# Graph-attention layer, edge pairs: the transposes of the next pair move ahead of all four projections of this pair

## Chip, cores and metric

One core of a Trainium2 chip runs the whole program, a kernel written instruction by instruction for the five engines (TensorE, VectorE, ScalarE, GpSimd, SyncE), which run side by side and meet at semaphores. The metric is the device time of one execution in microseconds; the median of several runs counts.

## What is computed

A node table `x` of 50,000 rows of 256 floats is normalised and passed through a ReLU; on the result runs a graph-attention layer with 12,500 edges and 8 heads, followed by a normalisation, a feed-forward block of width 1024, a second normalisation and the residual. The part that matters here is what every edge needs:

```
h = relu(layernorm(x))
x_src, x_dst = h @ W_src.T, h @ W_dst.T
alpha = leaky_relu(sum(x_src[src] * a_s) + sum(x_dst[dst] * a_d))   # per edge and head
a = softmax of alpha over the edges of one dst, times the edge weight
out = segment_sum(x_src[src] * a, dst)
```

So for each edge two rows of `x` are fetched (the source's and the destination's), normalised and multiplied with the projection weights.

## The kernel before

The work has two large stages, one after the other: the edges (the first 570 us or so, of which 41 to 419 us are the edge pairs spoken of here), then the nodes in 98 groups of 512 rows.

The edges are padded to 98 chunks of 128. Two chunks make a pair, and there are 49 pairs (`NPAIR`). A pair is four tiles of 128 rows: two tiles of destination rows, two of source rows. The loop over the pairs is written out in full, each engine with its own function `pair(j)`, so an engine's instructions stand in exactly the order of the Python code, and each starts only when the one ahead of it has started and its semaphores are there. The steps of one pair, with the line on which each is issued:

- GpSimd, `gather` (L653): four indirect DMAs fetch the pair's rows into one of four buffers of `xb` (`XB = 4`); tile t waits for the ReLU of tile t four pairs back. In every third pair one indirect DMA of the index bookkeeping (`place`, L663) follows.
- VectorE, `front_stats` (L377, L381): mean and variance of the four tiles, three pairs ahead of the projections.
- ScalarE, `front_root` (L391), then VectorE, `front_rstd` (L398 to L409): scale and shift, for two pairs at a time, in the even steps.
- ScalarE, `front_relu` (L417): four ReLUs write the pair's `h`.
- TensorE, `front_turn` (L426): eight 128x128 transposes of `h` into the PSUM tile `ps_t`, of which there is one; it waits for all four ReLUs, and for the pair before to have left `ps_t`.
- ScalarE, `front_hi` (L435): two copies of `ps_t` rounded into `zt_hi`; VectorE, `front_lo` (L442): two subtractions that leave the remainder in `zt_lo`, the last readers of `ps_t`.
- TensorE, `front_project` (L459): 12 matmuls of 288 columns for the two destination tiles into `ps_x`, then 12 of 272 columns for the two source tiles into `ps_f` or `ps_a`; the first waits for `zt_lo` of its pair. Each of the four tiles ends with an increment of `xs_done`.
- ScalarE: after two tiles, the copy of the destination projections (L803) and of their scores (L804); after four, that of the source scores (L807).
- VectorE, `message` (L1005): weighs the source projections and subtracts the copied ones; SyncE stores the result.

In step j TensorE now issues the projections of tiles 0 and 1 of pair j, the transposes of pair j+1, and the projections of tiles 2 and 3. ScalarE issues the copies L803 and L804, `front_hi` of pair j+1, `front_root` in even steps, the copy L807, and the ReLUs of pair j+2. In the traces most SBUF tiles of this stage are parts of one tensor and are called `arena`.

Of the kernel before, what the change touches and what calls it, by code (L numbers as in the profile page):

```python
# [36 lines left out]
TG = 4  # L37
# [44 lines left out]
def wait_count(eng, sem, count):  # L82

    if not (isinstance(count, int) and count <= 0):
        eng.wait_ge(sem, count)
# [32 lines left out]
def build(nc, x, ends_cols, next_cols, type_cols, weight_cols, dst_line, w_src_t, w_dst_t,  # L118
          att_src, att_dst, bias, g1, b1, g2, b2, g1_cols, b1_cols, w1_t, ffn_b1_cols, w2_t, ffn_b2, out):
    NROWS, D = x.shape  # L120
# [6 lines left out]
    NPAIR = NCH // 2  # L127
# [4 lines left out]
    SC = 2 * HEADS  # L132
    WV = D + 2 * SC
# [23 lines left out]
    with ExitStack() as ctx:  # L157
# [40 lines left out]
        def part(dims, dt=None):  # L198

            n = int(np.prod(dims))  # L200
            a = arena[:, used[0]:used[0] + n]
            used[0] += n
            assert used[0] <= ARENA
            if dt is not None:
                a = a.bitcast(dt)
            if len(dims) == 2:
                a = a.rearrange("p (a b) -> p a b", a=dims[0])
            if len(dims) == 3:
                a = a.rearrange("p (a b c) -> p a b c", a=dims[0], b=dims[1])
            return a  # L210
# [29 lines left out]
        src_sc, dst_sc = part([NCH, SC]), part([NCH, 2 * SC])  # L240
        msg_out = part([MB, 2, D])
        base = part([4, D])
# [50 lines left out]
        def pb(name):  # L293
            return ctx.enter_context(nc.psum_tensor(name, [P, 2, 512], F32))
        ps_t, ps_x, ps_f, ps_a = pb("ps_t"), pb("ps_x"), pb("ps_f"), pb("ps_a")
# [87 lines left out]
        def front_slots(q):  # L383

            return min(2, NPAIR - 2 * q), slice(2 * (q % 2), 2 * (q % 2) + min(2, NPAIR - 2 * q))

        def front_root(eng, q):

            pairs, at = front_slots(q)
            eng.wait_ge(x_stats, TG * (2 * q + pairs))  # L390
            eng.activation(root[:, at, :], mv[:, at, :, 1], ACT.Sqrt, bias=eps[:, :], scale=1.0).then_inc(x_root, 1)  # L391
# [20 lines left out]
        def front_relu(eng, f):  # L412

            eng.wait_ge(x_scaled, f.n // 2 + 1)
            wait_count(eng, xt_turned, KC * (f.n - 1))
            for t in range(TG):
                eng.activation(h[:, f.par, t, :], xb[:, f.off % XB, t, :], ACT.Relu,  # L417
                               bias=shift[:, f.off % 4, t:t + 1], scale=rstd[:, f.off % 4, t:t + 1]).then_inc(h_ready, 1)

        def front_turn(eng, f):  # L420

            eng.wait_ge(h_ready, TG * f.n + TG)
            wait_count(eng, xt_lo, KC * f.n)
            for k in range(KC):
                for t in range(TG):
                    ins = eng.transpose(ps_t[:, k, t * P:(t + 1) * P], h[:, f.par, t, k * P:(k + 1) * P],  # L426
                                        ident[:, :])
                ins.then_inc(xt_turned, 1)

        def front_hi(eng, f):  # L430

            wait_count(eng, xs_done, TG * (f.n - 1))
            for k in range(KC):
                eng.wait_ge(xt_turned, KC * f.n + k + 1)
                eng.copy(zt[0][:, f.par, k, :], ps_t[:, k, :]).then_inc(xt_hi, 1)  # L435
# [9 lines left out]
        def front_project(eng, f, t, c1):  # L445

            if t == 0:
                eng.wait_ge(xt_lo, KC * f.n + KC)
            if t < 2:
                wait_count(eng, xs_out, 2 * (f.n - 1) + 1)  # L450
                to = ps_x[:, t, 0:c1]
            else:
                wait_count(eng, msg_made, 2 * (f.n - 2) + t - 1)
                wait_count(eng, xs_out, 2 * (f.n - 1))
                to = (ps_f if f.par == 0 else ps_a)[:, t - 2, 0:c1]
            n = 0
            for k in range(KC):
                for a, b in ((0, 0), (0, 1), (1, 0)):
                    ins = eng.matmul(to, zt[a][:, f.par, k, t * P:(t + 1) * P],  # L459
                                     proj[b][:, k, 0:c1], start=(n == 0), stop=(n == 3 * KC - 1))  # L460
                    n += 1
            ins.then_inc(xs_done, 1)
# [311 lines left out]
        def _(act):  # L774
# [13 lines left out]
            def ffn_hi():  # L788
                act.wait_ge(setup_step, 16 + KC + 1 + D // SQ)
                for k in range(KC):  # L790
                    act.copy(lift[0][:, k, :], w_lift[:, k, :]).then_inc(proj_hi_ready, 1)
                for k in range(KC):
                    act.copy(ffn1[0][:, k, :], w1[:, k, :]).then_inc(proj_hi_ready, 1)
                act.copy(ffn2[0][:, :, :], w2).then_inc(proj_hi_ready, 1)

            def pair(j):
                src = ps_f if j.par == 0 else ps_a
                for t in range(TG):
                    if j.exists(NPAIR):
                        if t == 1:  # L800
                            act.wait_ge(xs_done, TG * j.n + 2)
                            wait_count(act, msg_made, 2 * (j.n - 1))
                            act.copy(base[:, 2 * j.par:2 * j.par + 2, :], ps_x[:, :, 0:D])  # L803
                            act.copy(dst_sc[:, 2 * j.n:2 * j.n + 2, :], ps_x[:, :, D:WV]).then_inc(xs_out, 1)  # L804
                        if t == 3:
                            act.wait_ge(xs_done, TG * j.n + TG)
                            act.copy(src_sc[:, 2 * j.n:2 * j.n + 2, :], src[:, :, D:D + SC]).then_inc(xs_out, 1)  # L807
                    if t == 1 and (j + 1).exists(NPAIR):
                        front_hi(act, j + 1)
                    if t == 1 and j.n % 2 == 0 and (j + 2).exists(NPAIR):  # L810
                        front_root(act, j.n // 2 + 1)
                if (j + 2).exists(NPAIR):
                    front_relu(act, j + 2)
                if j.n == 2:
                    ffn_hi()
            steps(act, pair, -2, NPAIR, *PAIR_LOOP)


# [570 lines left out]
        def _(pe):  # L1389
# [11 lines left out]
            def pair(j):  # L1401
                if j.n == 1:
                    pe.wait_ge(hidden_made, 1)
                for t in range(TG):
                    if j.exists(NPAIR):
                        front_project(pe, j, t, WV if t < 2 else D + SC)
                    if t == 1 and (j + 1).exists(NPAIR):
                        front_turn(pe, j + 1)
            pe.wait_ge(bounds_step, 1)
            for n, at in enumerate((1, P, 0)):  # L1410
                ins = pe.transpose(ps_x[:, 0, n * NCH:(n + 1) * NCH], line_f[0:NCH, at:at + 1].to_broadcast([NCH, P]), ident[0:NCH, 0:NCH])
# [1 line left out]
            pe.wait_ge(weights_split, 2 * KC)  # L1413
            pe.wait_ge(bounds_step, 2)
            steps(pe, pair, -1, NPAIR, *PAIR_LOOP)

            pe.wait_ge(alpha_ready, 1)
# [186 lines left out]
```

## Time and profile before

| | us |
|---|---|
| median of 3 runs | 3088.92 |
| lowest and highest of them | 3086.07, 3097.81 |
| the profiled execution, its own time | 3081.08 |
| its span on the profile | 3079.3 |
| edge pairs, from the first projection to the end of the last | 378.1 |

A profile row names the line, the engine, the operation and the tiles; the time in brackets, or behind the bar in a table of groups, is what the engine stood idle just before, with what ended that. PE is TensorE, DVE VectorE, ACT ScalarE, POOL GpSimd. PEclk is the share of TensorE's full clock that was granted. The ends of matmuls are modelled from their starts. A releaser called "remote" or "issue" is one that the records do not tell.

### The profile page before, as it was taken

To read this page: it belongs to the slowest core of one execution; us is meant where nothing else is said; L and a number is where in the kernel's file an instruction comes from. 1 tells how busy PE (TensorE), PEld (TensorE's weight loads), DVE (VectorE), ACT (ScalarE), POOL (GpSimd) and SP (SyncE) were. 2 spreads that over 40 slices of the span, in tenths; PEclk is the share of its full clock that TensorE was granted. 3 is DMA by queue.
4 is the path that set the end of the run, shared out by engine and by line. 5 is a ranking of instruction groups with operands and counts; after the bars stand their busy time and mean duration, and the time that the engine had idled before them with its cause. 6 is when DMAs were issued, how large, how long until landed. Compare 5 with 4: busy or idle time off the path is not lost.

```text
span 3079.3 us, 55241 instructions
## 1 busy us (share of the span) xinstructions
PE 2828.1 (92%) x18391; PEld 2571.4 (84%) x18391; DVE 2303.5 (75%) x6041; ACT 1802.0 (59%) x3180; POOL 2205.9 (72%) x1689
## 2 busy tenths in 40 slices
PE   4666637699999999999999999999999999999998
PEld 4666635589999999999999999999999999999998
DVE  5655577477777777777777777777777777777776
ACT  4555536356666666666666666666666666666664
POOL 5545546577777777777777777777777777777773
PEclk9888869799999999999999999999999999999999
DMA  6434358455555555555555555555555555555551
GB/s 150 105 95 101 101 121 229 122 129 150 145 145 147 147 146 150 150 145 144 144 144 146 149 145 144 148 147 145 144 144 144 145 146 147 149 146 146 145 138 63
DMA packets 596929, 430.65 MB, mean 140 GB/s; under 512 B 430522, under 2 KB 533472, under 8 KB 596645
## 3 DMA queue, kind: packets, MB, share of 16 engines
q1 hardware_dynamic: 563908, 348.13, 39.3%
q0 software_dynamic: 31616, 77.93, 14.0%
q8 instruction: 148, 2.42, 0.3%
q14 instruction: 137, 1.11, 0.1%
q10 hardware_dynamic: 1120, 1.05, 0.1%
HBM read 247.76 MB, written 179.26 MB: 139 GB/s over the span
## 4 chain that ended last, share of the span: by engine, by line
PE 79%; POOL 1%; DMA 0%; DVE 0%; ACT 0%; issue 0%; SPq 0%; DVEq 0%; POOLq 0%; ACTq 0%
PE ps_f L1472 35%; PE ps_x L1511 9%; PE ps_t L1487 6%; PE ps_t L1489 6%; PE ps_a L1487 6%; PE ps_a L1489 6%; PE ps_t L1488 6%; PE ps_a L1488 6%; POOL arena L696 0%; DMA arena<-z_rows 0%; ACT arena L870 0%; POOL arena L714 0%; DMA arena<-sums,node_rows 0%; DMA z_rows<-arena 0%; POOL zt_lo L734 0%
## 5 line engine op out<-in xcount | busy, mean ns | idle before, releaser
L850 ACT ACTIVATE act_hi<-ps_f,hidden_bias 128x512 fp32r<-128x512 f32 x784 | 537.2, 685 | 924.4 <-PE ps_f L1472 924.3
L1332 DVE TENSOR_TENSOR act_lo<-ps_f,act_hi 128x512 fp32r<-128x512 f32 x784 | 539.7, 688 | 470.1 <-ACT ps_f L851 446.2
L1472 PE MATMUL ps_f<-zt_hi,ffn_hi 128*128 128x512 f32 x1568 | 618.3, 394 | 6.1 <-DVE act_lo L1332 4.7
L1472 PE MATMUL ps_f<-zt_hi,ffn_lo 128*128 128x512 f32 x1568 | 620.2, 396 | 0.0
L1472 PE MATMUL ps_f<-zt_lo,ffn_hi 128*128 128x512 f32 x1568 | 617.8, 394 | 0.0
L851 ACT ACTIVATE ps_f<-ps_f,hidden_bias 128x512 f32<-128x512 f32 x784 | 509.9, 650 | 0.0
L696 POOL DMA_INDIRECT arena<-sums,node_rows x391 | 403.8, 1033 | 112.2 <-issue 97.7
L1487 PE MATMUL ps_a<-ffn_hi,act_hi 128*128 128x256 f32 x1568 | 439.8, 280 | 0.0
L1489 PE MATMUL ps_a<-ffn_hi,act_lo 128*128 128x256 f32 x1568 | 439.1, 280 | 0.0
L1487 PE MATMUL ps_t<-ffn_hi,act_hi 128*128 128x256 f32 x1560 | 438.0, 281 | 0.0
L1488 PE MATMUL ps_a<-ffn_lo,act_hi 128*128 128x256 f32 x1568 | 437.9, 279 | 0.0
L1489 PE MATMUL ps_t<-ffn_hi,act_lo 128*128 128x256 f32 x1560 | 437.2, 280 | 0.0
L1488 PE MATMUL ps_t<-ffn_lo,act_hi 128*128 128x256 f32 x1560 | 436.0, 280 | 0.0
L1472 PEld LDWEIGHTS ps_f<-zt_hi,ffn_lo 128*128 128x128 f32 x1568 | 293.8, 187 | 71.6
L1472 PEld LDWEIGHTS ps_f<-zt_hi,ffn_hi 128*128 128x128 f32 x1568 | 294.4, 188 | 43.5 <-DVE act_lo L1332 5.3
L1472 PEld LDWEIGHTS ps_f<-zt_lo,ffn_hi 128*128 128x128 f32 x1568 | 294.4, 188 | 36.1
L653 POOL DMA_INDIRECT xb<-in_x,arena x196 | 189.4, 966 | 168.1 <-ACT h L417 122.0
L1488 PEld LDWEIGHTS ps_a<-ffn_lo,act_hi 128*128 128x128 f32 x1568 | 294.0, 187 | 18.4
L1487 PEld LDWEIGHTS ps_a<-ffn_hi,act_hi 128*128 128x128 f32 x1568 | 293.9, 187 | 18.1
L1487 PEld LDWEIGHTS ps_t<-ffn_hi,act_hi 128*128 128x128 f32 x1560 | 293.2, 188 | 18.0 <-issue 0.2
L1488 PEld LDWEIGHTS ps_t<-ffn_lo,act_hi 128*128 128x128 f32 x1560 | 292.8, 188 | 18.2
L1489 PEld LDWEIGHTS ps_a<-ffn_hi,act_lo 128*128 128x128 f32 x1568 | 295.2, 188 | 0.0
(243 smaller groups left out, 6744.5 us busy)
## 6 DMA issues: line engine op xcount, KB each, us to landing
xb<-in_x SPq DMA_DIRECT2D x97, 512.0 KB, 5.1
z_rows<-arena SPq DMA_DIRECT2D x97, 512.0 KB
arena<-z_rows SPq DMA_DIRECT2D x388, 128.0 KB
out<-arena SPq DMA_DIRECT2D x97, 512.0 KB, 4.3
h_rows<-h SPq DMA_DIRECT2D x96, 512.0 KB
arena<-h_rows SPq DMA_DIRECT2D x384, 128.0 KB, 3.6
msgs<-arena SPq DMA_DIRECT2D x49, 256.0 KB
arena<-msgs SPq DMA_DIRECT2D x49, 256.0 KB
```

The lines of the kernel that those rows point to most:

```text
L653: pool.indirect_dma_start(xb[:, b, t, :], None, x, bass.IndirectOffsetOnAxis(ap=at, axis=0)).then_inc(gathered[b], 16)
L696: pool.indirect_dma_start(rec[:, g.par, t, :], None, sums, bass.IndirectOffsetOnAxis(ap=at, axis=0)).then_inc(rec_in[g.par], 16)
L850: act.activation(act_hi[:, m % AB, :], ps_f[:, m % 2, :], ACT.Gelu, bias=hidden_bias[:, m:m + 1]).then_inc(act_hi_ready, 1)
L851: act.activation(ps_f[:, m % 2, :], ps_f[:, m % 2, :], ACT.Gelu, bias=hidden_bias[:, m:m + 1]).then_inc(act_f_ready, 1)
L1332: dve.tensor_tensor(act_lo[:, m % AB, :], ps_f[:, m % 2, :], act_hi[:, m % AB, :].bitcast(F32), ALU.subtract).then_inc(act_lo_ready, 1)
L1472: ins = pe.matmul(ps_f[:, m % 2, 0:cols], ffn1[a][:, k, m * P:(m + 1) * P], zt[b][:, i.par, k, 0:cols], start=(j == 0), stop=(j == 3 * KC ...
L1487: pe.matmul(to, act_hi[:, m % AB, cols], ffn2[0][:, m, :], start=(m == 0 and t % 2 == 0), stop=False, skip_group_check=True)
L1488: pe.matmul(to, act_hi[:, m % AB, cols], ffn2[1][:, m, :], start=False, stop=False, skip_group_check=True)
L1489: ins = pe.matmul(to, act_lo[:, m % AB, cols], ffn2[0][:, m, :], start=False, stop=(m == MF - 1), skip_group_check=True)
L1511: ins = pe.matmul(to, xt[b][:, k, t * P:(t + 1) * P], lift[c][:, k, :], start=(j == 0 and t % 2 == 0), stop=(j == 3 * KC - 1), skip_group_ ...
```

## The change

In step j TensorE issues the eight transposes of pair j+1 first, and then all four projections of pair j. ScalarE issues `front_hi` of pair j+1 first, then the copies L803 and L804, `front_root` in even steps, the copy L807 and the ReLUs of pair j+2. Nothing is added or left out; the waits stay with their instructions.

```diff
@@ ScalarE, pair(j)
-                for t in range(TG):
-                    if j.exists(NPAIR):
-                        if t == 1:
-                            act.wait_ge(xs_done, TG * j.n + 2)
-                            wait_count(act, msg_made, 2 * (j.n - 1))
-                            act.copy(base[...], ps_x[:, :, 0:D])
-                            act.copy(dst_sc[...], ps_x[:, :, D:WV]).then_inc(xs_out, 1)
-                        if t == 3:
-                            act.wait_ge(xs_done, TG * j.n + TG)
-                            act.copy(src_sc[...], src[:, :, D:D + SC]).then_inc(xs_out, 1)
-                    if t == 1 and (j + 1).exists(NPAIR):
-                        front_hi(act, j + 1)
-                    if t == 1 and j.n % 2 == 0 and (j + 2).exists(NPAIR):
-                        front_root(act, j.n // 2 + 1)
+                if (j + 1).exists(NPAIR):
+                    front_hi(act, j + 1)
+                if j.exists(NPAIR):
+                    act.wait_ge(xs_done, TG * j.n + 2)
+                    wait_count(act, msg_made, 2 * (j.n - 1))
+                    act.copy(base[...], ps_x[:, :, 0:D])
+                    act.copy(dst_sc[...], ps_x[:, :, D:WV]).then_inc(xs_out, 1)
+                if j.n % 2 == 0 and (j + 2).exists(NPAIR):
+                    front_root(act, j.n // 2 + 1)
+                if j.exists(NPAIR):
+                    act.wait_ge(xs_done, TG * j.n + TG)
+                    act.copy(src_sc[...], src[:, :, D:D + SC]).then_inc(xs_out, 1)
                 if (j + 2).exists(NPAIR):
                     front_relu(act, j + 2)
@@ TensorE, pair(j)
-                for t in range(TG):
-                    if j.exists(NPAIR):
+                if (j + 1).exists(NPAIR):
+                    front_turn(pe, j + 1)
+                if j.exists(NPAIR):
+                    for t in range(TG):
                         front_project(pe, j, t, WV if t < 2 else D + SC)
-                    if t == 1 and (j + 1).exists(NPAIR):
-                        front_turn(pe, j + 1)
```

## Rows read from the trace of the kernel before

**Rows 1.** Windows view, the stage of the edge pairs: busy us of each engine, granted clock, DMA share, GB/s.
```profile
41.10:419.20 378.10, 256.98 (x1560) 238.99 (x1560) 224.70 (x792) 197.19 (x462) 195.02 (x203) 0.84 0.44 101
```

**Rows 2.** Timeline, GpSimd, after the edge work.
```profile
567.46 1.02 POOL L764 DMA_INDIRECT sums<-arena  x1 [15.80 <-DVE arena L1384]
```

**Rows 3.** Waits in the stage of the edge pairs: us in total, times, longest.
```profile
PE ps_x L459 <- DVE zt_lo L442: 98.5, 28, 9.4
DVE zt_lo L442 <- ACT zt_hi L435: 94.0, 24, 6.3
...
PE ps_t L426 <- ACT h L417: 23.8, 22, 2.4
```

**Rows 4.** Groups of instructions in that stage: count | busy, mean ns | idle before, releasers.
```profile
L653 POOL DMA_INDIRECT xb<-in_x,arena x176 | 169.8, 965 | 161.6 <-ACT h L417 122.0 <-issue 39.6
...
L803 ACT COPY arena<-ps_x 128x512 f32<-128x512 f32 x49 | 28.5, 582 | 88.8 <-remote 45.2 <-PE ps_f L459 19.0 <-PE ps_x L459 9.9
```

**Rows 5.** Timeline, TensorE, a late pair: start, duration, what, [idle before <-releaser].
```profile
403.95 0.29 PE L459 MATMUL ps_a<-proj_hi,zt_lo 128*128 128x272 f32 x1
404.30 0.40 PE L459 MATMUL ps_x<-proj_hi,zt_hi 128*128 128x288 f32 x1
...
406.49 1.09 PE L426 MATMUL ps_t<-ident,h 128*128 128x128 f32 x8 [0.34 <-ACT h L417]
407.34 0.37 PE L459 MATMUL ps_f<-proj_hi,zt_hi 128*128 128x272 f32 x1
...
408.80 0.29 PE L459 MATMUL ps_f<-proj_hi,zt_lo 128*128 128x272 f32 x1
```

**Rows 6.** Timeline, ScalarE, the same pair.
```profile
404.28 0.19 ACT L807 COPY arena<-ps_a 128x32 f32<-128x32 f32 x1 [0.91 <-PE ps_a L459]
404.36 2.08 ACT L417 ACTIVATE h<-xb,shift,rstd 128x256 f32<-128x256 f32 x4
406.34 0.57 ACT L803 COPY arena<-ps_x 128x512 f32<-128x512 f32 x1
...
408.20 0.31 ACT L391 ACTIVATE root<-mv,eps 128x4 f32<-128x4 f32 x1
```

**Rows 7.** Timeline, all engines, one mid-stage pair and the start of the next.
```profile
275.46 1.01 POOL L663 DMA_INDIRECT row_of<-arena  x1 [0.30 <-issue]
...
275.54 0.40 PE L459 MATMUL ps_x<-proj_hi,zt_hi 128*128 128x288 f32 x1 [1.22 <-DVE zt_lo L442]
...
277.23 1.03 PE L426 MATMUL ps_t<-ident,h 128*128 128x128 f32 x8
...
280.55 0.95 POOL L653 DMA_INDIRECT xb<-in_x,arena  x1 [0.30 <-issue]
282.59 0.59 ACT L803 COPY arena<-ps_x 128x512 f32<-128x512 f32 x1 [5.69 <-remote]
...
285.27 0.19 DVE L398 RECIPROCAL root<-root 128x8 f32<-128x8 f32 x1
...
285.41 0.61 PE L459 MATMUL ps_x<-proj_hi,zt_hi 128*128 128x288 f32 x1 [5.64 <-DVE zt_lo L442]
...
286.10 0.17 DVE L409 SCALAR_TENSOR_TENSOR shift<-mv,rstd 128x8 f32<-128x8 f32 x1
...
287.17 0.94 POOL L653 DMA_INDIRECT xb<-in_x,arena  x1 [5.67 <-ACT h L417]
...
288.45 1.66 PE L426 MATMUL ps_t<-ident,h 128*128 128x128 f32 x8
...
289.86 0.37 PE L459 MATMUL ps_a<-proj_hi,zt_hi 128*128 128x272 f32 x1
```

**Rows 8.** Timeline, TensorE, after a gap.
```profile
183.79 1.94 PE L426 MATMUL ps_t<-ident,h 128*128 128x128 f32 x8 [1.95 <-ACT h L417]
```

**Rows 9.** Windows view, before and after the end of that gap.
```profile
177.10:183.80 6.70, 4.57 (x35) 4.02 (x33) 3.64 (x13) 3.88 (x10) 4.81 (x5) 1.00 0.34 106
183.90:187.20 3.30, 3.30 (x16) 3.30 (x17) 0.54 (x5) 0.00 (x0) 2.69 (x3) 0.50 1.04 79
```

More of the change, by code:

```diff
@@ L797, in pair @@
                 src = ps_f if j.par == 0 else ps_a
-                for t in range(TG):
-                    if j.exists(NPAIR):
-                        if t == 1:
-                            act.wait_ge(xs_done, TG * j.n + 2)
-                            wait_count(act, msg_made, 2 * (j.n - 1))
-                            act.copy(base[:, 2 * j.par:2 * j.par + 2, :], ps_x[:, :, 0:D])
-                            act.copy(dst_sc[:, 2 * j.n:2 * j.n + 2, :], ps_x[:, :, D:WV]).then_inc(xs_out, 1)
-                        if t == 3:
-                            act.wait_ge(xs_done, TG * j.n + TG)
-                            act.copy(src_sc[:, 2 * j.n:2 * j.n + 2, :], src[:, :, D:D + SC]).then_inc(xs_out, 1)
-                    if t == 1 and (j + 1).exists(NPAIR):
-                        front_hi(act, j + 1)
-                    if t == 1 and j.n % 2 == 0 and (j + 2).exists(NPAIR):
-                        front_root(act, j.n // 2 + 1)
+                if (j + 1).exists(NPAIR):
[3 more added lines that the diff above has]
+                    wait_count(act, msg_made, 2 * (j.n - 1))
+                    act.copy(base[:, 2 * j.par:2 * j.par + 2, :], ps_x[:, :, 0:D])
+                    act.copy(dst_sc[:, 2 * j.n:2 * j.n + 2, :], ps_x[:, :, D:WV]).then_inc(xs_out, 1)
+                if j.n % 2 == 0 and (j + 2).exists(NPAIR):
+                    front_root(act, j.n // 2 + 1)
+                if j.exists(NPAIR):
+                    act.wait_ge(xs_done, TG * j.n + TG)
+                    act.copy(src_sc[:, 2 * j.n:2 * j.n + 2, :], src[:, :, D:D + SC]).then_inc(xs_out, 1)
                 if (j + 2).exists(NPAIR):
```

## The prediction

> **What bounds the kernel now.** I began with the stage that the change touches and asked whether its length reaches the end. The windows view over the 49 edge pairs [rows 1] gives 378.1 us, 7.72 us a pair. Behind it GpSimd's last scatter of the edge sums starts only when VectorE's last edge result is there, after an idle time of 15.80 us [rows 2], and the node stage begins behind that. So a microsecond more or less in the pairs is one at the end; a gain of more than about 16 us should be checked against GpSimd's own list there, but that list starts when the pairs' gathers end, so it moves with them.
>
> In the stage no engine is full: TensorE is busy 257.0 of 378.1 us, VectorE 224.7, ScalarE 197.2, GpSimd 195.0, the DMA engines 44% [rows 1]. It is bound by a ring of waits. TensorE's projections waited 98.5 us for VectorE's remainder `zt_lo`, that waited 94.0 us for ScalarE's `zt_hi` [rows 3], and GpSimd's gathers waited 122.0 us for the ReLUs [rows 4].
>
> The timeline shows two kinds of pair. In a late pair, when the gathers are over, ScalarE follows TensorE at once: the last matmul starts at 403.95 and takes 0.29, the copy L807 starts at 404.28, the ReLUs at 404.36, the transposes at 406.49 [rows 5, 6]. In the middle of the stage the second destination tile's last matmul must have ended by about 277.4, just as the transposes started at 277.23, yet the copy L803 starts at 282.59 after 5.69 us of idle, released by "remote" [rows 7]. GpSimd has meanwhile issued five indirect DMAs in a row, from 275.46 to 281.5. TensorE's news reached ScalarE 5 us late; such waits of L803 make 45.2 us [rows 4]. I can't see what holds the news; I see that it happens late in an unbroken run of GpSimd's DMAs, and mostly in the second of two pairs. The long gap then lets the clock fall: the next pair's first 12 matmuls take 3.04 us (285.41 to 288.45) and its transposes 1.41 (to 289.86) [rows 7]; at full clock the same take 1.69 (275.54 to 277.23) [rows 7] and 0.85 (406.49 to 407.34) [rows 5].
>
> By the Trainium skill (Perfetto Trace Analysis, Tensor Engine Instruction) a matmul's end in the trace is computed from its size, and the semaphore goes out only when PSUM has acknowledged the bytes. The late pair agrees (0.04 us behind the end), the middle one shows what such an end can hide (5 us); taken by the ends alone the loop below would cost 0.1 us a pair less.
>
> **Today's pair as a sum.** At full clock TensorE needs 0.85 (transposes) + 1.69 (12 matmuls) + 1.75 (the other 12: 407.34 to 408.80 + 0.29) = 4.29 us [rows 5, 7]. It was busy 257.0 / 49 = 5.24, so the low clock costs 0.95; it was idle 121.1 / 49 = 2.47. Together 7.71.
>
> **The change, part by part.**
>
> *Half removed from the path.* The chain transposes, `zt_hi`, `zt_lo` now has all four projections as cover (3.44 us at full clock), not two (1.75). `zt_lo` is needed only by the next step's transposes, which must find `ps_t` free. The 98.5 us of waits for it go. ScalarE's `zt_hi`, first in its list, is ready about 2 us behind the start of the transposes; the copy L803 can't start before 0.85 + 1.69 = 2.5 us, so the copy isn't held up: cost nothing. VectorE's remainder has a whole pair of slack.
>
> *What is late next: the ReLUs.* The transposes of pair j+1 need all four ReLUs, which ScalarE issues at the end of step j-1, behind L807, and that waits for the fourth projection. Now two projections of step j lie between, and hide most of it: the transposes waited 23.8 us in all [rows 3], 0.34 in the late pair [rows 5]. After the change nothing lies between. TensorE ends step j-1; 0.04 later L807 starts, 0.08 later the ReLUs, which take 2.08, and 0.05 later the transposes start: 404.24 to 406.49, 2.25 us of idle in each pair [rows 5, 6]. Behind the waiting transposes all four projections stand in TensorE's list; for them wait L803, L807, VectorE's message and SyncE's store.
>
> *Every other pair waits longer.* In even steps the ReLUs need VectorE's scale and shift, whose root ScalarE issues behind L803 and L804. L803 starts 0.04 behind the second tile's end; the root about 0.6 later, 0.31 long [rows 6]; VectorE's five small operations take 1.00 (285.27 to 286.27) [rows 7]. So these ReLUs start 2.0 us behind the second projection's end. The fourth ends 1.6 behind it (1.75 less the 0.15 by which a matmul's end overlaps the next one's start), and L807 lets the others start 0.12 later, at 1.7: 0.3 more, idle 2.55. Mean 2.40, almost exactly the 2.47 of now, but in every pair instead of 5 us in every second.
>
> *The gathers.* The moved steps issue no DMA. GpSimd needs four times 1.25 us and in every third pair 1.3 more, 5.4 us a pair; below the loop, so no bound. Its runs become evenly spread with 1 to 3 us between them. The late news, worth 45.2 / 49 = 0.92 a pair today, should mostly go, as its runs are no longer joined: I take 0.1, bounds 0 [rows 5, 6] and 0.92 [rows 4].
>
> *The clock.* Behind gaps of about 2 us it fell: the transposes at 183.79 stood behind 1.95 us of idle [rows 8], and the granted clock is 1.00 before and 0.50 behind it [rows 9]; the four other gaps of 1.95 to 2.4 us between projections and transposes in the stage end the same way, and none of up to 1.4 us does. The new gaps are 2.25 and 2.55, but the work between them is longer (4.29 against 1.69), so some will not do it. A fall at the start of a pair costs 0.56 + 1.35 = 1.91. The bounds are 0 and all of the pair at low clock, 0.56 + 1.35 + 1.35 = 3.26. I take three pairs in four: 1.43, against 0.95 now, when only about every second pair has a long gap.
>
> **The sum.** 4.29 + 2.40 + 1.43 + 0.10 = 8.22 against 7.71: +0.5 us a pair, 49 pairs, +25 us. On the profiled execution 3081 becomes 3106. That execution stands 8 us under the median of the runs and 5 under their lowest, so for the median I predict 3089 + 25 = 3114 us.
>
> **Rivals.**
>
> *The clock holds (faster).* 4.29 + 2.40 + 0.1 = 6.8 a pair, -45 us: 3044. For it: gaps of 1.2 us did no harm, and 4.3 us of unbroken work stand between the gaps. Against it: five of five gaps of 2 us. It decides for a gain above 15 us if low clock and late news cost together less than 0.7 a pair.
>
> *The same.* If the late news belongs to the gathers' traffic and not to joined runs, or if the clock loses about as much as today, one loss is traded for the other: 7.4 to 8.0 a pair, 3074 to 3104, middle 3089. For it: idle 2.40 against 2.47.
>
> *The clock falls in every pair and stays low into its second half.* 4.29 + 2.40 + 2.6 + 0.1 = 9.4, +82 us: 3171. For it: any late news lengthens the gap, and five of five. Against: a low clock fills more of the pair with work, and today it rose again within one pair. [...]
>
> **Chances.** The forecast, +10 to +50, 0.47; the clock holds 0.18; the same 0.22; low throughout 0.13. About 0.5% (15 us) is what a measurement of this kernel tells from no change; a tenth of the forecast's cases lie under it. So faster 0.18, same 0.27, slower 0.55. The range leaves out the best of the gains and the worst of the last rival: 7.1 to 9.2 a pair, 3059 to 3162; the forecast's own is 3099 to 3139.
>
> **What would show it.** The waits of the projections for `zt_lo` should shrink from 98.5 us to a few, those of the transposes for the ReLUs rise from 23.8 to 110 or more; L803's "remote" waits should nearly go; GpSimd's runs should be separate; TensorE's busy time in the stage should be 270 us or more (under 230 would mean that the clock held); idle near 120. I am wrong if the granted clock of the stage is above today's 0.84, or if the news stays late although the runs are apart.

## The result, and the profile after

The changed kernel takes 3102.18 us in the median of 17 runs (3089.67 to 3118.47), the kernel before, run beside it, 3086.07 us (17 runs). The ratio is 1.0054, with an interval of 1.0038 to 1.0070: about 17 us slower, just over the 15 us that the prediction took as the least that can be told from no change. The profiled execution has a span of 3108.5 us, 29.2 more than before, so it lies on the long side of its runs, as the one before lay on the short side.

Windows view of the changed kernel, from the first projection to the end of the last (the columns of [rows 1]), and under it the waits in the same stretch:

```profile
44.77:429.80 385.03, 240.87 (x1554) 230.46 (x1552) 225.78 (x784) 199.27 (x460) 194.36 (x201) 0.89 0.39 99
```

```profile
PE ps_t L426 <- ACT h L417: 141.4, 46, 5.9
POOL xb L653 <- ACT h L417: 133.7, 85, 3.9
...
ACT arena L803 <- PE ps_x L459: 42.3, 30, 2.3
...
ACT arena L809 <- remote: 18.7, 10, 3.6
```

The pairs take 385.0 us, 6.9 more than before [rows 1]. TensorE's waits for `zt_lo`, 98.5 us before [rows 3], are gone; its transposes wait 141.4 us for the ReLUs instead of 23.8. But TensorE was busy for 16 us less than before, at a granted clock of 0.89 instead of 0.84, and the label "remote" stands at the copy out of the fourth projection (now L809) where L803 had it [rows 4].

A label tells only part of the late news. I also counted the starts themselves: how long behind the projection's modelled end and behind ScalarE's own coming free, whichever is later, a copy begins. By this count L803 was more than 0.15 us late in 17 of the 49 pairs before, 72.0 us together, and in 23 pairs of the changed kernel, 19.0 us together. In the changed kernel 27 of the second projections ended inside a run of GpSimd's indirect DMAs (less than 0.8 us between two), and 21 of these copies were late; of the 22 others 2 were.

The timeline of all engines in one pair, with GpSimd's run of five DMAs:

```profile
203.67 0.95 POOL L653 DMA_INDIRECT xb<-in_x,arena  x1 [2.59 <-ACT h L417]
204.91 1.09 PE L426 MATMUL ps_t<-ident,h 128*128 128x128 f32 x8 [3.10 <-ACT h L417]
...
207.30 0.29 PE L459 MATMUL ps_x<-proj_hi,zt_lo 128*128 128x288 f32 x1
207.43 0.95 POOL L653 DMA_INDIRECT xb<-in_x,arena  x1 [0.30 <-issue]
...
208.68 1.01 POOL L663 DMA_INDIRECT row_of<-arena  x1 [0.31 <-issue]
208.80 0.29 PE L459 MATMUL ps_f<-proj_hi,zt_lo 128*128 128x272 f32 x1
209.35 0.59 ACT L803 COPY arena<-ps_x 128x512 f32<-128x512 f32 x1 [2.62 <-PE ps_f L459]
209.83 0.22 ACT L804 COPY arena<-ps_x 128x64 f32<-128x64 f32 x1
209.94 0.31 ACT L391 ACTIVATE root<-mv,eps 128x8 f32<-128x8 f32 x1
210.90 0.19 ACT L809 COPY arena<-ps_f 128x32 f32<-128x32 f32 x1 [0.65 <-remote]
211.32 2.07 ACT L417 ACTIVATE h<-xb,shift,rstd 128x256 f32<-128x256 f32 x4 [0.24 <-DVE shift L409]
...
213.45 1.97 PE L426 MATMUL ps_t<-ident,h 128*128 128x128 f32 x8 [4.37 <-ACT h L417]
```

The destination projections end at 207.59, but L803 starts at 209.35; the fourth projection ends at 209.09, but L809 starts at 210.90, 0.65 of that after ScalarE had come free. Root, scale and ReLUs follow, and the gap in front of the transposes is 4.37 us where the prediction had 2.55. TensorE's clock falls over that gap from its upper level (2.4 GHz) to the lower (1.2 GHz); windows view, columns as in [rows 9], before the gap and behind it:

```profile
203.00:209.00 6.00, 4.09 (x32) 3.96 (x32) 3.85 (x12) 2.93 (x6) 4.11 (x5) 1.00 0.35 112
213.45:215.40 1.95, 1.95 (x9) 1.95 (x10) 0.43 (x5) 0.59 (x1) 1.32 (x2) 0.50 0.82 88
```

Beyond the pairs there are two more places. One is the start. The timeline of the changed kernel, GpSimd, TensorE and ScalarE:

```profile
30.09 0.95 POOL L653 DMA_INDIRECT xb<-in_x,arena  x1 [0.30 <-issue]
...
31.28 1.94 PE L426 MATMUL ps_t<-ident,h 128*128 128x128 f32 x8 [2.77 <-issue]
...
36.34 1.02 POOL L663 DMA_INDIRECT row_of<-arena  x1 [0.30 <-issue]
39.78 0.59 ACT L435 CAST zt_hi<-ps_t 128x512 fp32r<-128x512 f32 x1 [8.64 <-remote]
```

The first transposes end at 33.22, and ScalarE learns of them at 39.78, after GpSimd's unbroken run has ended at 37.36. In the kernel before, the second of these copies came as late:

```profile
39.76 0.58 ACT L435 CAST zt_hi<-ps_t 128x512 fp32r<-128x512 f32 x1 [6.42 <-remote]
```

The first projection starts 3.7 us later than before because the second pair's transposes now stand ahead of it. The other place is the sums stage behind the pairs, where GpSimd places the rest of the row indices (L663) while the other engines sum the edges. The timeline of its start, TensorE, ScalarE and VectorE:

```profile
481.39 1.86 PE L1495 MATMUL ps_t<-ident,h 128*128 128x128 f32 x8
483.09 0.38 PE L1442 MATMUL ps_f<-ident,arena 128*128 128x128 f32 x2
...
491.67 0.59 ACT L859 CAST xt_hi<-ps_t 128x512 fp32r<-128x512 f32 x1 [8.10 <-issue]
...
500.77 0.59 ACT L859 CAST xt_hi<-ps_t 128x512 fp32r<-128x512 f32 x1 [8.51 <-remote]
504.27 0.63 ACT L839 ACTIVATE arena<-ps_f,arena 128x128 f32<-128x128 f32 x2 [2.91 <-remote]
...
505.70 0.69 DVE L1230 TENSOR_TENSOR arena<-ps_a,rows 128x512 f32<-128x512 f32 x1 [17.74 <-remote]
```

Transposes that end at 483.25 are copied at 491.67 and 500.77, and all stand still until 505.70. GpSimd's L663 DMAs ran through this stretch one behind the other with 0.30 us between them. GpSimd's last scatter, at 567.46 before [rows 2]:

```profile
596.80 1.02 POOL L764 DMA_INDIRECT sums<-arena  x1 [18.96 <-DVE arena L1382]
```

It is 29.3 us later: 3.7 from the start, 6.9 from the pairs, 18.7 from the sums. Behind it nothing changed (2511.7 us to the end, 2511.8 before). The wait of 17.7 us in the sums is one event of one execution; the medians differ by less, so it is likely not in all runs.

### The profile page after: what moved, and what is told of

The parts are those of the page before. It is cut to its first block, busy times and chain, and to the rows that moved or that the text cites. A ratio compares the mean times of both kernels' runs of the same rounds, so it can differ in the third digit from the quotient of the medians.

```text
span 3108.5 us, 55241 instructions
## 1 busy us (share of the span) xinstructions
PE 2815.3 (91%) x18391; PEld 2568.3 (83%) x18391; DVE 2307.9 (74%) x6041; ACT 1808.8 (58%) x3180; POOL 2209.4 (71%) x1689
## 3 DMA queue, kind: packets, MB, share of 16 engines
q8 instruction: 148, 2.42, 0.3%
q10 hardware_dynamic: 1120, 1.05, 0.1%
## 4 chain that ended last, share of the span: by engine, by line
PE 79%; POOL 1%; DVE 1%; DMA 0%; ACT 0%; issue 0%; SPq 0%; DVEq 0%; POOLq 0%; ACTq 0%
PE ps_f L1470 35%; PE ps_x L1509 9%; PE ps_t L1487 6%; PE ps_t L1486 6%; PE ps_a L1487 6%; PE ps_t L1485 6%; PE ps_a L1486 6%; PE ps_a L1485 6%; POOL arena L696 0%; ACT arena L868 0%; DMA arena<-z_rows 0%; POOL arena L714 0%; DMA z_rows<-arena 0%; DMA arena<-sums,node_rows 0%; POOL arena L702 0%
```

## The experiments

Every kernel below was timed beside the kernel before on the same chip; a ratio is to that. "Pairs" is the stretch from the first projection to the last in the profiled execution.

**1. ScalarE's half alone.** The kernel before, with ScalarE's half of the diff; TensorE keeps its order.

```diff
-  if t == 1: copies L803, L804;  front_hi;  front_root     # then, at t == 3, L807; ReLUs
+  front_hi;  copies L803, L804;  front_root;  L807;  ReLUs
```

> Only ScalarE's half of the change: zt_hi of the next pair stands ahead of the copies L803 and L804, TensorE keeps its old order. By the theory that the pairs are bound by the ring last projection, L807, ReLUs, transposes, and that the ReLUs stay where they were, nothing much happens: 3085 us within 12 of the kernel before, the copies about 1 us later in each pair. By the rival that putting zt_hi first is what costs (the copies free ps_x late for the next projections) it takes most of the changed kernel's loss: 3095 or more.

3068.45 us, 15 less than the kernel before, ratio 0.9967 (0.9930 to 1.0003); pairs 359.9 us. Waits in the stage:

```profile
PE ps_x L459 <- DVE zt_lo L442: 70.2, 24, 7.2
ACT zt_hi L435 <- remote: 63.4, 14, 6.8
```

The late news has moved from L803 (45.2 us, [rows 4]) to `zt_hi`, which now stands ahead of it. If anything a gain, at the edge of what can be told.

**2. TensorE's half alone.**

```diff
-  projections 0, 1;  front_turn;  projections 2, 3
+  front_turn;  projections 0 to 3
```

> Only TensorE's half: the transposes of the next pair ahead of all four projections, ScalarE keeps its old order (copies L803 and L804, then zt_hi). By the theory, the idle time of TensorE in front of the transposes comes from the order on TensorE alone and zt_hi has slack: as the changed kernel, 3102 within 10, transposes waiting for the ReLUs about 150 us in all. By the rival that blames ScalarE's order: as the kernel before, 3086.

3125.59 us, ratio 1.0135 (1.0106 to 1.0163); pairs 417.4 us. Slower than expected, though the transposes' waits for the ReLUs came to 156.3 us, as forecast. With `zt_hi` behind L803, root, scale and ReLUs come later still; the timeline of an even step (TensorE, ScalarE):

```profile
204.39 1.09 ACT L435 CAST zt_hi<-ps_t 128x512 fp32r<-128x512 f32 x2
205.34 0.33 ACT L391 ACTIVATE root<-mv,eps 128x8 f32<-128x8 f32 x1
...
207.33 2.08 ACT L417 ACTIVATE h<-xb,shift,rstd 128x256 f32<-128x256 f32 x4 [1.58 <-DVE shift L409]
...
209.46 1.97 PE L426 MATMUL ps_t<-ident,h 128*128 128x128 f32 x8 [4.20 <-ACT h L417]
```

So the loss belongs to TensorE's half, through the ReLUs, and ScalarE's half takes part of it back.

**3. ReLUs ahead of the copies.** The changed kernel, with root and ReLUs of pair j+2 right behind `front_hi`, ahead of L803, L804 and L809.

```diff
-  front_hi;  L803, L804;  front_root;  L809;  ReLUs
+  front_hi;  front_root;  ReLUs;  L803, L804;  L809
```

> The changed kernel with ScalarE's list turned round: zt_hi, root, the four ReLUs of the pair after next, and only then the copies L803, L804 and L807. The ReLUs then lie under the projections. By the theory TensorE's idle time falls from 2.25 to 2.6 us a pair to under 1, the pair from 8.0 to 5.5 to 6.3 us (GpSimd's own 5.4 is the floor), -80 to -120 us: 2980 to 3020. By the rival that the gathers' traffic sets the pace (its late news moves along), pairs stay near 7.7: 3080 to 3095.

3150.22 us, ratio 1.0217 (1.0182 to 1.0251); pairs 432.8 us: the theory missed by over 100 us. Waits in the stage:

```profile
DVE arena L1002 <- ACT arena L810: 176.1, 44, 7.2
...
ACT root L391 <- DVE mv L381: 41.8, 22, 6.7
ACT h L417 <- DVE shift L409: 41.1, 23, 2.1
```

The message on VectorE waits 176.1 us for the copy that now stands behind the ReLUs (L810 in this kernel); in VectorE's list the statistics of a later pair stand behind the message, and root, scale and the next ReLUs wait for those. But the order is not all of it. The timeline of TensorE, GpSimd and ScalarE in one pair:

```profile
206.96 0.29 PE L459 MATMUL ps_a<-proj_hi,zt_lo 128*128 128x272 f32 x1
...
209.36 0.94 POOL L653 DMA_INDIRECT xb<-in_x,arena  x1 [0.30 <-issue]
...
210.59 0.19 ACT L810 COPY arena<-ps_a 128x32 f32<-128x32 f32 x1 [4.47 <-PE ps_f L459]
```

The fourth projection ends at 207.25 and ScalarE is free before that, yet L810 starts at 210.59, when a run of nine DMAs (199.28 to 210.30) is over. By the count of starts L810 is late in 21 pairs, 92.0 us together, each time behind a projection that ended inside a run of 8 to 11 DMAs. So the ring closes over the message, and the late news lengthens it; what this order would cost without the late news was not measured.

**4. Work in the gap.** The changed kernel, with 16 transposes of the identity into `ps_t` ahead of `front_turn`, to keep TensorE's clock up.

```diff
+  for n in range(16):
+      pe.transpose(ps_t[:, n // 8, ...], ident[:, :], ident[:, :])
   front_turn(pe, j + 1)
```

> The changed kernel with 16 transposes of the identity (about 1.75 us at full clock, the result overwritten by the next transposes) filling TensorE's gap in front of the real ones. By the theory the clock's falls cost 0.75 us a pair; they go, nothing else changes: TensorE's granted clock in the pairs above 0.95, total 3102 - 35 = 3065 within 12. By the rival that the low clock costs nothing because the news from TensorE comes late anyway at full clock: 3100 within 10, with longer waits of L803 and L807.

3090.79 us, ratio 1.0027 (0.9995 to 1.0058); pairs 377.4 us at a granted clock of 0.94. By the ratios that is some 8 us better than the changed kernel (1.0054), of the 35 expected, and the two intervals overlap: the clock is nearly held, but L809 now waits 26.3 us for "remote" (18.7 before it). While the news is late, holding the clock gave back little, if anything; what the low clock alone costs the run does not show.

**5. ReLUs ahead of the last copy only.**

```diff
-  L803, L804;  front_root;  L809;  ReLUs
+  L803, L804;  front_root;  ReLUs;  L809
```

> The changed kernel with one move in ScalarE's list: the four ReLUs of the pair after the next stand ahead of the copy out of the fourth projection instead of behind it. Theory (the ring of the changed kernel closes over the copy behind the fourth projection and the ReLUs): in odd steps the ReLUs can start behind the second projection's copies, at about 3.1 us from the transposes instead of 4.4, so the gap in front of the transposes falls from 2.25 to about 1 us in every second pair; in even steps they still wait for VectorE's scale. About -0.6 us a pair, and less low clock: 3060 to 3090. Rival (the ReLU-first run showed that a copy that stands behind the ReLUs makes the message late, and with it the statistics and the scale that the next ReLUs wait for): the pairs alternate between short and long ones, and the time is that of the changed kernel or worse, 3100 to 3150.

3106.50 us, ratio 1.0058 (1.0020 to 1.0097), as the changed kernel; pairs 381.9 us. As the rival said: the message's wait for its copy grew from 65.8 to 125.9 us.

**6 and 7. No indirect DMAs in the pairs' gathers.** GpSimd's gathers replaced by SyncE's direct loads of the same bytes, in the kernel before (6) and in the changed one (7).

```diff
-  pool.indirect_dma_start(xb[:, b, t, :], None, x, IndirectOffsetOnAxis(ap=at, axis=0))
+  sp.dma_start(xb[:, b, t, :], x[GR * j.n + t * P:GR * j.n + (t + 1) * P, :])
```

> The kernel before, with GpSimd's four indirect gathers of each pair replaced by four direct loads of the same size from consecutive rows, issued by SyncE. The rows loaded are not those of the edges, so the output is not the reference's: the run asks only whether the late news from TensorE belongs to GpSimd's indirect DMAs. Theory (it does): the waits of the base copy L803 that are put down to remote (45.2 us before) go to under 10, the pair falls to 6 to 6.5 us, 3000 to 3035. Rival (it belongs to the transfers' traffic or to something else): the remote waits stay above 30 us and the time is within 15 us of the kernel before, 3070 to 3100.

> The changed kernel with the same replacement of the gathers by direct loads from consecutive rows (the output is not the reference's). Theory (the prediction's loop, with the late news taken out): the gap in front of the transposes is 2.25 and 2.55 us by turns in every pair, with 0.75 to 1.4 us of low clock a pair: 7.4 to 8.1 us, 3055 to 3095, and against the kernel before with direct loads 30 to 70 us slower, as the change then only costs. Rival (no late news from the gathers): within 10 us of the changed kernel, 3092 to 3112, and no slower than the kernel before with direct loads by more than the 17 us of now.

Before: 2992.30 us, ratio 0.9704 (0.9673 to 0.9736). Changed: 3059.12 us, 0.9906 (0.9873 to 0.9940). The stage in 6 and, below it, in 7:

```profile
40.90:319.30 278.40, 223.29 (x1560) 202.69 (x1560) 222.67 (x792) 193.60 (x460) 21.85 (x22) 0.97 0.48 137
```

```profile
42.10:383.40 341.30, 222.53 (x1554) 212.11 (x1552) 224.32 (x787) 199.53 (x459) 22.02 (x22) 0.93 0.38 111
```

With the gathers gone the kernel before falls from 7.72 to 5.68 us a pair, lower than expected, though the DMA engines move as many bytes in less time (137 GB/s against 101). No wait of this copy for "remote" is left, and by the count of starts it is late in none of the 49 pairs of either run. The late news belongs to GpSimd's indirect DMAs, not to the amount of traffic; that these loads read consecutive rows is a second difference, which experiment 9 does without. And without the late news in the pairs the change costs 67 us (3059.12 less 2992.30), not 17. In the profiled executions 63 us of the difference lie in the pairs: the idle time of 7 is (341.30 - 222.53) / 49 = 2.42 us a pair, that of 6 is 1.12.

**8. Transposes behind the first projection.** ScalarE's list of the changed kernel, TensorE between the two orders.

```diff
-  front_turn;  projections 0 to 3
+  projection 0;  front_turn;  projections 1 to 3
```

> ScalarE's list of the changed kernel, with the eight transposes on TensorE behind the first of the four projections (before: behind the second; changed: ahead of all). Theory: one projection of 0.85 us covers the ReLUs and three, 2.6 us, cover the chain of zt_hi and zt_lo, so neither gap is as long as in the two kernels: idle time in front of the transposes about 1.5 us, for zt_lo about 0.5 to 1, pair 6.8 to 7.2 us, 3035 to 3060. Rival 1 (what counts is late news and it falls anywhere): as ScalarE's list alone, 3060 to 3080. Rival 2 (the copy out of the second projection, now behind the transposes and zt_hi, makes root, scale and ReLUs late, as with TensorE's list alone): 3090 to 3125.

3071.26 us, ratio 0.9958 (0.9937 to 0.9979); pairs 363.4 us: rival 1. Both waits are shorter (99.3 us for the ReLUs, 25.7 for `zt_lo`), but "remote" still holds L809 for 17.2 us and `zt_hi` for 14.6.

**9. A pause in GpSimd's runs.** The changed kernel, with one small operation on GpSimd between the second and third gather.

```diff
   for t in range(TG):
+      if t == 2:
+          pool.tensor_tensor(pause[:, j.n, :], ones[...], minus_half[:, 0:TG], ALU.pow)
       pool.indirect_dma_start(xb[:, b, t, :], ...)
```

> The changed kernel with one small power operation on GpSimd (about 1.15 us by its like in the trace) between the second and the third gather of every pair: GpSimd does more, but its runs of indirect DMAs are broken in two. Theory (TensorE's news is held by an unbroken run): the copies behind the second and fourth projections are late by 0.3 us a pair or less instead of about 0.7, the pairs fall from 385 to 355 to 370 us, 3070 to 3090 us in all. Rival (what counts is the number of indirect DMAs, broken or not, or GpSimd's list becomes the bound, and the gathers come later): pairs 385 to 410 us, 3102 to 3130.

3044.62 us, ratio 0.9878 (0.9832 to 0.9925): GpSimd does 1.05 us more in each pair, and the kernel is 58 us faster than the changed one, more than expected. The stage, and the timeline of the start (GpSimd, TensorE, ScalarE), to be held against the fence with 39.78 above:

```profile
37.61:387.40 349.79, 223.01 (x1554) 212.65 (x1552) 225.73 (x791) 198.89 (x459) 249.61 (x252) 0.94 0.53 110
```

```profile
31.41 1.94 PE L427 MATMUL ps_t<-ident,h 128*128 128x128 f32 x8 [2.70 <-ACT h L418]
...
31.67 1.04 POOL L653 TENSOR_TENSOR pause<-ones,minus_half 128x4 f32<-128x4 f32 x1
32.53 0.58 ACT L436 CAST zt_hi<-ps_t 128x512 fp32r<-128x512 f32 x1 [1.27 <-issue]
...
32.91 1.00 POOL L656 DMA_INDIRECT xb<-in_x,arena  x1 [0.19 <-issue]
```

The same transposes, started 0.13 us later, reach ScalarE 7.25 us earlier, while GpSimd is in its pause. In the middle of the stage most gaps are now those of the prediction, 2.25 after odd steps and 2.6 after even ones. Timeline of TensorE:

```profile
232.59 1.97 PE L427 MATMUL ps_t<-ident,h 128*128 128x128 f32 x8 [2.25 <-ACT h L418]
...
240.93 1.09 PE L427 MATMUL ps_t<-ident,h 128*128 128x128 f32 x8 [2.63 <-ACT h L418]
```

**10. Paced placements.** The changed kernel, GpSimd's last placements held back by the sums.

```diff
+  if c.n >= 59:
+      pool.wait_ge(rec_made, c.n - 58)
   pool.indirect_dma_start(row_of[b], ...)
```

> The changed kernel with GpSimd's last 39 row placements in the sums stage each held back until VectorE has made a sum that it would else run ahead of, so that they no longer form one unbroken run; nothing else is changed. Theory (the 17.7 us wait of VectorE at the start of the sums, released by remote, is the same late news): no wait for remote of more than 5 us there, the sums stage takes 88 to 98 us in the profile instead of 111, and the median falls by 8 to 18 us, to 3084 to 3094. Rival (the wait comes from something else, or pacing only moves GpSimd's list behind the sums, where the last scatter waits for it): stage 105 us or more, or the scatter later, 3100 to 3120.

3095.91 us, ratio 1.0035 (1.0015 to 1.0055). In the profiled execution the last scatter comes at 581.59, 15.2 us earlier than in the changed kernel, and VectorE's waits for "remote" in the sums fall from 23.6 (the longest 17.7) to 6.1 us (the longest 5.9, where under 5 was expected). The median fell by 6 us, under the 8 to 18 expected, and the two intervals overlap.

**11. Experiment 8 with the pacing of 10.**

> The transposes behind the first projection, ScalarE's list of the changed kernel, and the same pacing of the placements in the sums stage. Theory (two sources of loss, both of them late news, add up): 3050 to 3066, faster than the kernel before by 20 to 35 us. Rival (the sums stage of this order had lost little, 94 us with 10 us of remote waits, and pacing costs as much as it saves): 3066 to 3080, as without pacing.

3070.90 us, ratio 0.9949 (0.9925 to 0.9972): as without pacing, the rival's case.

**12. The pause in the kernel before.**

> The kernel before (transposes behind the second projection, ScalarE's old list) with the same power operation on GpSimd between the second and third gather of every pair. It asks whether the change itself helps once TensorE's news comes on time. Theory (the change only costs then, as the two runs with direct loads showed): the pair can't fall to the 5.7 us of the run with direct loads, because GpSimd's list with the pause takes about 6.8 us a pair (four times 0.97 and 0.30, a third of 1.3, and 1.05 and 0.30); pairs 333 to 348 us, 3025 to 3045, as fast as the changed kernel with the pause or up to 20 us faster. Rival (the pause helps in the changed kernel because there it falls where the news of the second projection is due; in the order of before that news falls elsewhere): pairs 358 to 378 us, 3065 to 3090, and the change is worth something with the pause.

3020.27 us, ratio 0.9788 (0.9758 to 0.9817): the fastest kernel here that does all the work, 24 us ahead of the changed kernel with the pause. The stage:

```profile
33.00:363.30 330.30, 233.74 (x1560) 215.16 (x1560) 226.05 (x792) 196.04 (x463) 251.53 (x254) 0.94 0.56 118
```

6.74 us a pair, at the length of GpSimd's own list as estimated beforehand (6.8); its gathers now wait 16.4 us for the ReLUs, against 122.0 [rows 4]. The news is not all on time here: by the count of starts L803, L807 and `zt_hi` (here L806, L810 and L436) are 64 us late together, against 96 in the kernel before and 12 in experiment 9. Even so the old order is the better one with the pause, as it is with direct loads.

## Why the prediction was right, and where it was not

The time was inside the range, and its sign and size near the forecast (+25 expected, +17 measured). But it came together out of two mis-sized terms and two places outside the sum; that the total lay so near was in part luck.

**The ring of the ReLUs: right.** `zt_lo` no longer holds the projections; the ReLUs hold the transposes in every pair. The idle time of 2.40 a pair was worked out from [rows 5, 6, 7]; the run without late news in the pairs shows 2.42 (experiment 7), and experiment 9 gaps of 2.25 and 2.63. But the 2.47 of the kernel before, which I set beside it as "almost exactly" the same, was not of the same kind: it held the late news, and without that it is 1.12 (experiment 6). The ring of the ReLUs is the larger cost, and the late news hid most of the difference.

**The clock: mis-sized.** I took 1.43 us of low clock a pair, a fall in three of four. Measured: 240.87 / 49 = 4.92 busy, less 4.29 of work, 0.63; TensorE was busy for 240.9 us and not the 270 or more that I had named. Counted in the timeline, the eight transposes took over 1.6 us in 17 of 48 pairs, in the kernel before in 16. The step that failed is the reading of five gaps of about 2 us as a rule for the new loop, where 4.29 us of work stand between the gaps; I had named that as a reason why some would not fall, and gave it too little weight. Nor was the term independent of the next one: 14 of the 17 stood behind a gap of 3.9 us or more, their own or that of the pair before, and in 11 of these 14 a copy (L803 or L809) started 1.7 us or more late in that gap or just before it. Most of the low clock that did come followed the late news. With the news mostly on time (experiment 9) it is 223.01 / 49 - 4.29 = 0.26.

**The late news: mis-sized, and the reason was half right.** I took 0.10, because GpSimd's runs would no longer be joined. They are apart (133.7 us of idle time in 85 places), and L803's late starts fell from 72.0 to 19.0 us; but a run of four or five DMAs, some 5 to 6 us, still held the news of most projections that ended inside it. Idle time is (385.03 - 240.87) / 49 = 2.94, so 0.54 beyond the ring, inside the bounds of 0 to 0.92. Both signs that I had named for being wrong, a clock above 0.84 and news late although the runs are apart, were there.

**The sum.** 4.29 + 2.40 + 0.63 + 0.54 = 7.86 against the 8.22 predicted: in the pairs +6.9 us, not +25. What makes up for it in the profiled execution is the start (+3.7) and the sums stage (+18.7), which I had left at nothing. The start is a matter of the order, not of late news, which both kernels have there: with the pause the first projection still comes 4.6 us later in the changed order (37.61 in experiment 9, 33.05 in 12). In the sums the long waits are late news. How much of the sums' loss belongs to the change stays open: waits of VectorE of 14 to 18 us for "remote" stand at the start of this stage in the changed kernel and in experiments 4, 5 and 7, which share its order on TensorE, but experiments 2, 3 and 9 share it too and have none above 5 us, like the kernel before and experiments 1, 6 and 12 with the old order. These are single executions; pacing took the long wait away in one, and 6 us from the median.

**The rivals.** "The same" named the cause that counted (late news that stays), and its 7.4 to 8.0 a pair holds the 7.86. "The clock holds" came about in part, but its 6.8 a pair needs late news of 0.1 as well; experiment 9 comes near to both, at 349.79 / 49 = 7.14. The rival with the clock low in every pair did not come about (17 starts of 48).

## What to carry to other kernels

Where a loop's period is longer than the work and the waits that can be seen, look at which engine's news comes late, and what GpSimd does at that moment: a wait with the releaser "remote" inside an unbroken run of indirect DMAs was the largest loss in the kernel before, and a 1.05 us operation put into the run brought 66 us in that kernel and 58 in the changed one, 48 and 35 of them in the pairs. The label finds only part of it: compare the start of a waiting instruction with the end of what it waits for. Before an order of work is judged, take such a disturbance out: with it the new order cost 17 us, without it 67. A gap that is moved is not saved: cover for one chain (`zt_lo`) was taken from another (the ReLUs), and putting those first moved the ring to the message.

## What the runs showed of the hardware

- A signal of TensorE reached ScalarE and VectorE late while GpSimd issued indirect DMAs with 0.30 us between them: 6.6 us (33.22 to 39.78) at the start, 8.4 and 17.5 us in the sums (483.25 to 491.67 and 500.77). An operation of 1.04 us in the run let it pass at that place (the copy at 32.53 in experiment 9); with direct loads of as many bytes from SyncE no copy of the destination projections was late in the pairs. Not every signal inside a run is late: in the kernel before L803 was late in 17 of the 44 pairs whose second projection ended inside one, and in none of the other 5. In the words of the Trainium skill (Perfetto Trace Analysis, Tensor Engine Instruction) the semaphore goes out once PSUM has acknowledged the bytes; the traces show the delay, not where in that path it arises, and that stays open.
- Both kernels with the pause also have a shorter node stage, whose code is the same: from the last scatter to the end 2497.8 us in experiment 9 and 2499.1 in 12, against 2511.7 and 2511.8 without it, and 2510 to 2514 in all other kernels here. Their start is earlier too (the first projection at 37.61 and 33.05, against 44.77 and 41.12), which the early news explains; the 13 us of the nodes are not explained, and some of what the pause gains is theirs. The pairs' own gain is 35 us in experiment 9 and 48 in 12; in experiment 9 another 19 us are the sums stage, which had no long wait there.
